# Two layer norms multiply the variance twice by its estimate on VectorE

## The edit

For the norms MLP and ATTN, ScalarE no longer squares the estimate. VectorE multiplies the variance by the estimate in PSUM, in place, and then the product by the estimate again, into `newton`. The bank is released after the second multiply (its semaphore now counts two per chunk). FFN's norm is as before; `std0_sq` keeps only its part.

```diff
--- before.py
+++ after.py
@@ -734,7 +734,7 @@
 
         square = sb("square", [FULL, 3, 2, CHUNK])
         std0 = sb("std0", [WIDE, 3, 2, CHUNK])
-        std0_sq = sb("std0_sq", [WIDE, 3, 2, CHUNK])
+        std0_sq = sb("std0_sq", [WIDE, 2, CHUNK])
         scaled = sb("scaled", [WIDE, 3, 2, CHUNK])
         newton = sb("std_newton", [WIDE, 3, 2, CHUNK])
         normed_mlp = sb("normed_mlp", [WIDE, 2, CHUNK])
@@ -987,8 +987,9 @@
                     act.wait_ge(LN[n]["log"], c + 1)
                     act.activation(std0[:, n, b], std0[:, n, b], ACT.Exp, scale=-0.5, bias=consts[:, 1:2])\
                         .then_inc(LN[n]["std0"], 1)
-                    act.wait_ge(LN[n]["std0"], c + 1)
-                    act.activation(std0_sq[:, n, b], std0[:, n, b], ACT.Square).then_inc(LN[n]["std0_sq"], 1)
+                    if n == FFN:
+                        act.wait_ge(LN[n]["std0"], c + 1)
+                        act.activation(std0_sq[:, b], std0[:, n, b], ACT.Square).then_inc(LN[n]["std0_sq"], 1)
 
                 def steps():
                     log_exp_tables = False
@@ -1070,7 +1071,7 @@
 
                         c, b = task, task % 2
                         pe.wait_ge(LN[n]["square"], c + 1)
-                        take(VAR_BANK + n, LN[n]["newton"], c + 1)
+                        take(VAR_BANK + n, LN[n]["newton"], c + 1 if n == FFN else 2 * c + 2)
                         pe.matmul(psum[0:WIDE, VAR_BANK + n, 0:CHUNK], pair_ones[:], square[:, n, b], start=True, stop=True)\
                             .then_inc(LN[n]["var"], 1)
 
@@ -1239,14 +1240,21 @@
                 def normalised(n, task, out):
 
                     c, b = task, task % 2
-                    dve.wait_ge(LN[n]["std0_sq"], c + 1)
+                    variance = psum[0:WIDE, VAR_BANK + n, 0:CHUNK]
+                    dve.wait_ge(LN[n]["std0_sq" if n == FFN else "std0"], c + 1)
                     if c >= 2:
                         dve.wait_ge(LN[n]["normed"], c - 1)
-                    dve.scalar_tensor_tensor(newton[:, n, b], psum[0:WIDE, VAR_BANK + n, 0:CHUNK], CHANNELS * EPS_LN,
-                                             std0_sq[:, n, b], ALU.add, ALU.mult).then_inc(LN[n]["newton"], 1)
                     if n == FFN:
+                        dve.scalar_tensor_tensor(newton[:, n, b], variance, CHANNELS * EPS_LN, std0_sq[:, b],
+                                                 ALU.add, ALU.mult).then_inc(LN[n]["newton"], 1)
                         dve.wait_ge(prepared, PREPARED)
-                    dve.wait_ge(LN[n]["newton"], c + 1)
+                        dve.wait_ge(LN[n]["newton"], c + 1)
+                    else:
+                        dve.scalar_tensor_tensor(variance, variance, CHANNELS * EPS_LN, std0[:, n, b],
+                                                 ALU.add, ALU.mult).then_inc(LN[n]["newton"], 1)
+                        dve.wait_ge(LN[n]["newton"], 2 * c + 1)
+                        dve.tensor_tensor(newton[:, n, b], variance, std0[:, n, b], ALU.mult).then_inc(LN[n]["newton"], 1)
+                        dve.wait_ge(LN[n]["newton"], 2 * c + 2)
                     dve.wait_ge(LN[n]["scaled"], c + 1)
                     dve.scalar_tensor_tensor(out, newton[:, n, b], 1.5 / KAPPA, scaled[:, n, b], ALU.subtract, ALU.mult,
                                              reverse0=True, saturate=False if n == FFN else None).then_inc(LN[n]["normed"], 1)
```

## What the kernel has to compute

```python
x_norm = layernorm_cf(x, ln1_w, ln1_b)
x = x + nnmf_conv2d(jax.nn.relu(x_norm), w_nnmf)      # 25 iterations
xl = jnp.transpose(x, (0, 2, 3, 1))
h = layernorm_last(xl, ln2_w, ln2_b)                  # the norm called MLP
h = jax.nn.gelu(h @ w1 + b1, approximate=False) @ w2 + b2
xl = xl + h
...
t = t + attn(_ln_t(t), Wqkv, bqkv, Wff, bff)          # the norm called ATTN; attention without softmax
t = t + ffn(_ln_t(t), W1, b1, W2, b2)                 # the norm called FFN; linear layers quantised to fp8 and fp16
```

## Baseline

| | before |
|---|---|
| median of 3 runs | 3409.57 us (3407.51 to 3411.37) |
| profiled execution, its own time | 3409.92 us, span 3408.2 us, granted clock 0.976 |
| PE busy | 3223.5 us, 95% |
| DVE busy | 2768.5 us, 81% |
| ACT busy | 2178.6 us, 64% |
| POOL busy | 1779.2 us, 52% |
| 3060 to 3240 us (both halves): PE, DVE, ACT, POOL busy | 159.8, 132.6, 157.3, 68.1 of 180 us, clock 1.00 |
| 2960 to 3040 us (first half alone): PE, DVE, ACT, POOL busy | 72.9, 40.6, 70.3, 31.8 of 80 us, clock 1.00 |

### Its profile

The page is one execution under the profiler, slowest core; times in us unless marked ns, Lnnn a source line. Parts: engine busy times, 40 slices in busy tenths (PEclk is TensorE's granted clock), DMA queues, the critical chain, the costliest instruction groups (busy, mean ns, idle before and its releaser), DMA issues. The chain is left out here.

```text
span 3408.2 us, 48382 instructions
## 1 busy us (share of the span) xinstructions
PE 3223.5 (95%) x16286; PEld 2607.2 (76%) x16286; DVE 2768.5 (81%) x3432; ACT 2178.6 (64%) x3018; POOL 1779.2 (52%) x1194
## 2 busy tenths in 40 slices
PE   6899999999999999999999999999999996898876
PEld 3688888888888888888888888888888885455542
DVE  4788888888888888888888888888888886557764
ACT  4556666666666666666666666666666663788863
POOL 4555555555555555555555555555555554343320
PEclk9999999999999999999999999999999998899996
DMA  5111111111111111111111111111111113211000
GB/s 121 15 19 19 20 18 18 18 18 18 19 18 20 18 18 18 18 19 19 19 19 18 18 18 18 19 19 19 19 18 18 18 30 71 38 29 36 15 15 22
DMA packets 99122, 80.80 MB, mean 24 GB/s; under 512 B 43702, under 2 KB 98302, under 8 KB 99070
## 3 DMA queue, kind: packets, MB, share of 16 engines
q1 hardware_dynamic: 90814, 79.77, 14.9%
q10 hardware_dynamic: 8256, 0.38, 0.2%
HBM read 19.85 MB, written 14.49 MB: 10 GB/s over the span
## 5 line engine op out<-in xcount | busy, mean ns | idle before, releaser
L312 POOL TENSOR_TENSOR ratio_lo<-ratio,ratio_hi 120x784 fp32r<-120x784 f32 x400 | 688.8, 1743 | 696.0 <-ACT ratio_hi L505 696.0
L327 POOL TENSOR_TENSOR h_lo<-h,h_hi 120x784 fp32r<-120x784 f32 x384 | 660.0, 1738 | 493.5 <-ACT h_hi L546 493.5
L108 PE MATMUL banks<-ratio_hi,taps_hi 120*96 120x392 f32 x2400 | 835.8, 348 | 21.4 <-issue 9.9
L108 PE MATMUL banks<-h_hi,taps_hi 120*96 120x392 f32 x2316 | 816.2, 352 | 18.1 <-DVE h L682 3.8
L108 PE MATMUL banks<-ratio_lo,taps_hi 120*96 120x392 f32 x2400 | 833.1, 347 | 0.0
L108 PE MATMUL banks<-ratio_hi,taps_lo 120*96 120x392 f32 x2400 | 831.5, 346 | 0.0
L108 PE MATMUL banks<-h_lo,taps_hi 120*96 120x392 f32 x2316 | 800.7, 346 | 0.0
L108 PE MATMUL banks<-h_hi,taps_lo 120*96 120x392 f32 x2316 | 797.3, 344 | 0.0
L505 ACT ACTIVATE ratio_hi<-ratio 120x784 fp32r<-120x784 f32 x400 | 322.0, 852 | 712.4 <-DMA ratio<-ratio 708.3
L591 DVE SCALAR_TENSOR_TENSOR banks<-banks,rinv 96x784 f32<-96x784 f32 x384 | 375.8, 979 | 242.8 <-ACT rinv L486 242.8
L108 PEld LDWEIGHTS banks<-h_hi,taps_hi 120*96 120x96 f32 x2316 | 372.6, 161 | 134.1 <-DVE h L682 86.8
(11 more groups left out here) (186 smaller groups left out, 3748.6 us busy)
## 6 DMA issues: line engine op xcount, KB each, us to landing
ratio<-ratio SPq DMA_DIRECT2D x400, 63.0 KB
h<-h SPq DMA_DIRECT2D x384, 63.0 KB
xn<-x_scratch SPq DMA_DIRECT2D x32, 147.0 KB
h_scratch<-h SPq DMA_DIRECT2D x64, 73.5 KB
h_in<-h_scratch SPq DMA_DIRECT2D x16, 294.0 KB, 6.1
out<-result SPq DMA_DIRECT2D x16, 294.0 KB, 3.9
x_in<-in_x SPq DMA_DIRECT2D x16, 168.0 KB, 5.1
x_scratch<-in_x SPq DMA_DIRECT2D x8, 294.0 KB, 6.4
```

The lines of the kernel that those rows point to most:

```text
L108: last = pe.matmul(out, T[taps][:, kind, t, :], v[:, g * BLOCKS:(g + 1) * BLOCKS, at:at + SIDE], start=(n == 0), stop=(n == 3 * TAPS - 1))
L312: pool.tensor_tensor(inner_half(ratio_lo, k), rows_of(half(ratio[:, n % 2], k)), inner_half(ratio_hi, k).bitcast(F32), ALU.subtract).then_ ...
L327: pool.tensor_tensor(inner_half(h_lo, k), rows_of(half(h[:, n], k)), inner_half(h_hi, k).bitcast(F32), ALU.subtract).then_inc(S["h_lo_read ...
```

## Timing with the edit

The kernel needs nearly the same time, 0.24% more.

| | before | after |
|---|---|---|
| median of 10 runs each | 3412.72 us (3407.51 to 3414.57) | 3419.59 us (3416.36 to 3423.52) |
| ratio, 95% interval | | 1.0024 (1.0016 to 1.0033) |
| the profiled execution, its own time | 3409.92 us | 3422.95 us |
| DVE / ACT busy, whole span | 2768.5 / 2178.6 us | 2799.0 / 2146.8 us |

A forecast was written before the change was run, and what follows sets the result against it. The prediction took TensorE, with short hops through the one output bank, to pace the layers stage. It added 16 x 0.58 = 9.3 us to 3409.6, giving 3418.9, and forecast 3418.5 us, range 3411 to 3424.

The forecast's parts named there:

- relief of ScalarE brings nothing: Layers stage: removing 64 squares of 0.53 us on ScalarE only lengthens its existing idle time; nothing credited.
- The way to a faster kernel that the prediction named: Layers stage: ScalarE's order holds the loop, 16 full steps each lose 0.53 us, 8.5 us, 3401 us; chance of faster 0.07.
- ATTN's multiply is hidden and MLP's is not: Layers stage: ATTN's falls before `r`, where VectorE idles 1.44 us; MLP's delays TensorE 0.55 to 0.6 us.
- the steps of the first half alone lose nothing: Layers stage, first half alone: no cast precedes MLP's norm, so its bank is free in time; no loss.
- The sum: Layers stage: 16 full steps x 0.58 us = 9.3 us added to 3409.6, giving 3418.9 us.
- the number of steps: Layers stage: cast, MLP's norm and keys and values share steps 18 to 33, 16 steps, each charged 0.58 us.

## Afterwards

### Why the prediction was right, and its sum a little high

**The cause.** The change costs 0.61 us in a full step, because MLP's variance bank is released one VectorE multiply later and the second half of the keys-and-values matmuls is the next writer of that bank. The wait of its weight loads went from 0.20 to 0.81 us, and the step from 13.41 to 14.02 us. With both multiplies kept, but the bank released after the first of them, the step was 13.41 us and the kernel took 1.0000 (0.9991 to 1.0009) of the time before. That run keeps the number of VectorE instructions. It changes the moment of the release and, for that, where the first product is written (SBUF instead of PSUM), and the first multiply took 0.55 us there against 0.56. So the release is the cause.

**That relief of ScalarE brings nothing** was right but for one step. Before the change ScalarE waits for TensorE 1.36 us ahead of `o` in the full steps and 0.78 us ahead of the gelus in the steps of the first half alone. With the 64 squares left out and nothing in their place the kernel took 0.9996 (0.9987 to 1.0005) of the time before; the gelus' wait merely grew. The way to a faster kernel that the prediction named, 0.53 us off each of 16 full steps, did not exist: the full step stayed at 13.41 us, and only the last of the 16 became shorter, by 0.31 us.

**That ATTN's multiply is hidden and MLP's is not** was right. With only ATTN's norm multiplying twice the ratio was 1.0003 (0.9994 to 1.0012), and VectorE's idle time before `r` shrank from 1.44 to 0.84 us. With only MLP's norm doing so it was 1.0032 (1.0019 to 1.0044). After the change ATTN's bank is free 2.9 us before its next matmul starts (3200.98 and 3203.86 us in one step); MLP's is wanted at once, and VectorE comes to its norm late, straight out of the 1.61 us cast.

**That the steps of the first half alone lose nothing** was right: 9.21 us in both. There is no cast ahead of MLP's norm in them, and the weight loads of keys and values do not wait for it.

**The sum** had the right mechanism and was a little high. It took 16 steps (18 to 33) at 0.58 us each, 9.3 us. In the profiled executions these steps together grew by 8.6 us. Twelve of them grew by 0.59 to 0.62 us, somewhat more than 0.58, as two dependent instructions start 0.59 to 0.60 us apart though one lasts 0.57. Two grew by 0.53 us: there the weight load had not waited before the change, so a part of the multiply fitted into what room there was. The first grew by nothing, 11.31 us in both kernels: the cast ahead of MLP's norm took 0.77 us there instead of 1.61, and the bank was free before TensorE wanted it. The last grew by 0.31 us: there the missing square gives about as much back, as the run without the squares shows. So the number of steps was the term that was too large. The ratio of the timed runs gives 8.2 us, with an interval of 5 to 11. The predicted 3418.5 us stands beside 3419.59 us measured, but part of that closeness is chance, since the kernel before took 3412.72 us over all its runs and not the 3409.57 us that the sum started from; and 3418.5 is 0.4 us less than the sum's own 3418.9, for no reason given.

**What the profiled pair would have misled about.** The two profiled executions differ by 13.0 us in span. Of these 4.0 us lie ahead of the layers, where the two kernels are the same; among six kernels that share that part it ended between 2894.9 and 2901.4 us. Another 8.5 us lie in the stretch with full steps, 1.6 us after it, and 1.1 us were gained ahead of it. The length of a step and the wait within it are the safe readings (the twelve ordinary full steps took 13.41 to 13.43 us before and 14.02 or 14.03 us after); the difference of two spans is not.

**Why the release can't simply be dropped.** The Trainium skill, page "PSUM — Partial Sum Buffer", section "PSUM bank collisions raise a hardware error", has it that hardware doesn't arbitrate between two engines on one bank and that semaphores must guard a bank and not an address. All kernels here kept that guard, so no run shows a collision; what the runs show is its price when the guarded span grows by one instruction, 0.61 us a step.

### What to carry to other kernels

Moving work from one engine to another is judged by where the instruction falls in the order of its new engine and by what its result or its bank releases next, not by the busy shares: the same 0.57 us multiply cost 0.61 us a step in one norm and nothing in the other. When a PSUM bank has two users, let its last read be as early as possible: have the first instruction write its product to SBUF and go on from there, even if the second instruction then takes longer. Here that took the loss away and gained nothing: no kernel of this case was faster than the one before. And look first whether the engine to be relieved is waiting for anything but the pace-setter; if its idle time ends on TensorE step after step, relief buys only more idle time.

### What the runs showed of the hardware that was not expected

The second multiply of the two norms took longer beside GpSimd when both its inputs lay in SBUF, and did not when one of them lay in PSUM. With the product in PSUM all 64 took 566 to 568 ns, though a GpSimd instruction ran beside 33 of them. With the product in SBUF the 29 that had no GpSimd instruction beside them took 566 to 569 ns, the other 35 took 597 to 1461 ns (median of all 64: 764):

```profile
L1256 DVE TENSOR_TENSOR std_newton<-banks,std x64: 566/567/568, 2906.7 to 3301.1; 112x392 f32<-112x392 f32 x64
```

```profile
L1256 DVE TENSOR_TENSOR std_newton<-std_newton,std x64: 566/764/1461, 2902.3 to 3289.0; 112x392 f32<-112x392 f32 x64
```

The first line is of the kernel after, the second of the one that gives the bank back early (nanoseconds: least, median, most; then first and last start). The Trainium skill, page "GPSIMD Engine Reference", section "Specifications", names contention for the SBUF interfaces with VectorE instructions that have two SBUF inputs; the two lines agree.

The same thing gave a little back inside the change: `normed_mlp`, which has both inputs in SBUF, took 1.40 us in a full step before (first line) and 1.20 us after (second line).

```profile
3201.74 1.40 DVE L1251 SCALAR_TENSOR_TENSOR normed_mlp<-std_newton,scaled 112x392 f32<-112x392 f32 x1
```

```profile
3211.10 1.20 DVE L1259 SCALAR_TENSOR_TENSOR normed_mlp<-std_newton,scaled 112x392 f32<-112x392 f32 x1
```

After the change ScalarE's estimate for ATTN comes earlier, and GpSimd's `scaled` has ended when `normed_mlp` starts. GpSimd was busy during all of it before (`scaled` from 3201.70 us, then `x_sum`), and during 0.77 us of it after (`x_sum` until 3211.87 us). Nothing waits for `normed_mlp` within the step, so that gain was not worth anything here.
